# Adapter products in another column order, and filter work moved on VectorE and ScalarE

### What is the reference?

```python
def lora(x, ids, W, bias, A, B):          # x: 128 x 64 x 1024, rank 16, 32 adapters
    result = jnp.einsum('bsd,od->bso', x, W) + bias
    h = jnp.einsum('bsd,brd->bsr', x, A[ids])
    return result + jnp.einsum('bsr,bor->bso', h, B[ids])

def s4d(u, log_dt, C, log_A_real, A_imag, D, length):
    K = kernel_of(log_dt, C, log_A_real, A_imag)      # 64 heads x 1024 taps: exp, sin, cos
    y = irfft(rfft(u, 2 * L) * rfft(K, 2 * L))[..., :L] + u * D
    return y * (arange(L) < length)

x = x + lora(x, ...)
x = x + s4d(x, ...)
```

### What was edited?

`adapters_down` takes column half 1 before half 0 and signals each half (the counts of all waits on `m_h` are adapted); the fourth difference T4, which overwrites part of half 1 of x's low part, waits for the first signal only. On VectorE B is split ahead of `keep_own` and `split_h`, and the filter step of place 0 moves from before them to behind the split of T3. On ScalarE the filter step of place 0 moves from before the seeds c to before the seeds e, and that of place 1 from behind the splits of the next x to before `take_p5(0)`, with all splits of x behind that. At the start the weight sums and T2 of group 0 change places, and in the tail head 2 is written out with the residuals between its states.

```diff
@@ -726,7 +726,7 @@
                 elif t == 0:
                     act.wait_ge(ld_x, 16 * g)
                 if g > 0 and t == 0:
-                    act.wait_ge(m_h, g)
+                    act.wait_ge(m_h, 2 * g)
                     for p in range(2):
                         act.wait_ge(m_p1[p], turns(p, g - 1))
                 if g > 0 and t == HALF:
@@ -762,7 +762,7 @@
                     copy(b_st[rows, c, :, :], b_raw[rows, :, :]).then_inc(c_bhi, 1)
 
             def take_h(g):
-                act.wait_ge(m_h, g + 1)
+                act.wait_ge(m_h, 2 * (g + 1))
                 if g > 0:
                     act.wait_ge(st_x1[1], 16 * g)
                 copy(h_own[:, :], acc[R2:P, H_BANK, :]).then_inc(c_hlow, 1)
@@ -988,7 +988,6 @@
                 split_t(g, "T3")
                 if g == 1:
                     split_even(S1)
-                filter_step(g, 0)
                 seed_c(0, g)
                 seed_c(1, g)
                 out_11(0, g)
@@ -996,16 +995,15 @@
                 out_11(1, g)
                 if g < LAST:
                     split_a(g + 1)
+                filter_step(g, 0)
                 seed_e(0, g)
                 seed_e(1, g)
                 split_t(g, "T4")
+                filter_step(g, 1)
                 if g < LAST:
-                    for t in range(HALF):
+                    take_p5(0, g)
+                    for t in range(NT):
                         split_x(g + 1, t)
-                    take_p5(0, g)
-                    for t in range(HALF, NT):
-                        split_x(g + 1, t)
-                    filter_step(g, 1)
                 else:
                     split_filter(0)
                     split_u_early(0)
@@ -1042,10 +1040,21 @@
             take_state(1, 2)
             split_states(1, 2, 3)
             split_filter(3)
-            for r in range(2, 4):
-                residual_early(r)
-                residual_late(r)
-            for h in range(2, heads):
+            residual_early(2)
+            residual_late(2)
+            take_state(2, 0)
+            residual_early(3)
+            residual_late(3)
+            take_state(2, 1)
+            split_states(2, 0, 2)
+            split_u_early(4)
+            split_u_late(4)
+            take_state(2, 2)
+            split_states(2, 2, 3)
+            split_filter(4)
+            residual_early(4)
+            residual_late(4)
+            for h in range(3, heads):
                 ahead = h + 2 < heads
                 if h < EARLY - 2:
                     split_u_early(h + 2)
@@ -1121,13 +1130,15 @@
                 dve.tensor_tensor(v_raw[:, j, :, :, :], a, b, op).then_inc(c_vsum, 1)
                 dve.wait_ge(c_vsum, count)
 
-            def weight_sums():
-                a11, a22, a21 = v_raw[:, A11, :, :, :], v_raw[:, A22, :, :, :], a21_raw[:, :, :, :]
+            def weight_sum_1():
                 corner_residual(A11, ld_v11, 1)
                 corner_residual(A22, ld_v22, 2)
                 dve.wait_ge(ld_v21, 16)
-                v_sum(S1, a21, a22, ALU.add, 3)
-                v_sum(S3, a11, a21, ALU.subtract, 4)
+                v_sum(S1, a21_raw[:, :, :, :], v_raw[:, A22, :, :, :], ALU.add, 3)
+
+            def weight_sums_3_2():
+                a11 = v_raw[:, A11, :, :, :]
+                v_sum(S3, a11, a21_raw[:, :, :, :], ALU.subtract, 4)
                 v_sum(S2, v_raw[:, S1, :, :, :], a11, ALU.subtract, 5)
 
             def weight_sum_4():
@@ -1194,7 +1205,7 @@
 
             def t4(g):
 
-                dve.wait_ge(m_h, g + 1)
+                dve.wait_ge(m_h, 2 * g + 1)
                 dve.wait_ge(c_t["T2"], g + 1)
                 dve.tensor_tensor(t_source(g, "T4"), x_block(1, 0), t_source(g, "T2"), ALU.subtract).then_inc(c_t["T4"], 1)
 
@@ -1546,15 +1557,16 @@
             split_w(0)
             keep_residual_22()
             split_w(1)
+            weight_sum_1()
             split_a(0)
-            t2(0)
-            weight_sums()
+            weight_sums_3_2()
             split_b(0)
             keep_own(0)
             split_h(0)
             split_v(A11)
             weight_sum_4()
             split_v(A12)
+            t2(0)
             split_v(S2)
             t3(0)
             t4(0)
@@ -1582,16 +1594,19 @@
                 split_t(g, "T2")
                 if g == 1:
                     even_sum_3()
-                filter_step(g, 0)
+                if g == LAST:
+                    filter_step(g, 0)
+                split_b(g)
                 keep_own(g)
                 split_h(g)
-                split_b(g)
                 if g == 1:
                     split_even(S4)
                     split_even(S3)
                 split_t(g, "T3")
                 if g == 1:
                     split_even(S1)
+                if g < LAST:
+                    filter_step(g, 0)
                 split_t(g, "T1")
                 if g < LAST:
                     split_a(g + 1)
@@ -1701,14 +1716,14 @@
                     pe.wait_ge(c_hown, g)
                 if g == 3:
                     pe.wait_ge(c_zt, 1)
-                for c in range(2):
+                for c in (1, 0):
                     for t in range(NT):
                         pe.wait_ge(c_xlo, NT * g + t + 1)
                         for i, m in enumerate((x_hi, x_lo)):
                             mm = pe.matmul(half(acc[:, H_BANK, :], c),
                                            a_st[:, t, c, :, :].rearrange("p k r -> p (k r)"),
                                            half(m[:, t, :], c), start=t == 0 and i == 0, stop=t == NT - 1 and i == 1)
-                mm.then_inc(m_h, 1)
+                    mm.then_inc(m_h, 1)
 
             def plain_products(i, k):
                 r, ii = divmod(i, QT)
```

### What does the profiler show before the change?

How to read it: one execution, slowest core, us unless ns; L and a number is a source line. 1 busy time by engine, 2 the same in 40 slices (tenths; PEclk the granted TensorE clock), 3 DMA queues, 4 the chain that set the end, 5 groups by cost and what they waited for, 6 DMA issues and landing times.

```text
span 1120.5 us, 21549 instructions
## 1 busy us (share of the span) xinstructions
PE 1079.3 (96%) x8088; PEld 1042.4 (93%) x8088; DVE 848.1 (76%) x1263; ACT 716.0 (64%) x1260; POOL 27.4 (2%) x79
## 2 busy tenths in 40 slices
PE   9999898999998999999998999999999999999998
PEld 8899898999998999999898999999989999999997
DVE  6898776677696776787676776877468888888886
ACT  5665535646546646547536646547488888888885
POOL 0000000000000000000000000000000000000000
PEclk9999898999998999999999999999999999999999
DMA  8648657686666877787676877786889797888773
GB/s 300 216 151 293 234 198 236 201 286 222 234 219 221 246 276 228 249 283 223 218 240 204 244 281 239 234 289 206 315 262 336 286 337 292 327 297 344 284 278 132
DMA packets 162586, 284.62 MB, mean 254 GB/s; under 512 B 10739, under 2 KB 125620, under 8 KB 149044
## 3 DMA queue, kind: packets, MB, share of 16 engines
q1 hardware_dynamic: 162484, 283.26, 73.6%
HBM read 193.96 MB, written 89.26 MB: 253 GB/s over the span
## 4 chain that ended last, share of the span: by engine, by line
PE 76%; DVE 12%; ACT 6%; issue 3%; SPq 2%; DMA 1%; DVEq 0%; ACTq 0%
PE acc L1780 28%; PE acc L1940 23%; PE acc L1786 13%; PE acc L1708 4%; PE acc L1752 4%; PE acc L1975 3%; DVE t_lo L1080 1%; ACT L844 1%; DVE b_st L1080 1%; ACT t_hi L686 1%; DVE h_own L1224 1%; DVE h_own L1221 1%; ACT hh L686 1%; ACT L857 1%; DVE t_raw L1199 1%
## 5 line engine op out<-in xcount | busy, mean ns | idle before, releaser
L1080 DVE TENSOR_TENSOR t_lo<-t_raw,t_hi 128x1024 fp32r<-128x1024 f32 x64 | 78.3, 1224 | 113.5 <-ACT t_hi L686 113.0
L686 ACT ACTIVATE acc<-acc 128x512 f32<-128x512 f32 x93 | 53.2, 583 | 143.2 <-PE acc L1786 142.8
L1940 PE MATMUL acc<-u_hi,f_hi 128*128 128x512 f32 (+1 forms) x320 | 128.8, 403 | 0.0
L1780 PE MATMUL acc<-t_hi,v_lo 128*128 128x256 f32 x512 | 123.0, 279 | 0.0
L1780 PE MATMUL acc<-t_hi,v_hi 128*128 128x256 f32 x512 | 122.9, 279 | 0.0
L1780 PE MATMUL acc<-t_hi,w_pair 128*128 128x256 f32 x960 | 122.4, 279 | 0.0
L1940 PE MATMUL acc<-u_lo,f_hi 128*128 128x512 f32 (+1 forms) x320 | 118.3, 370 | 0.0
L1940 PE MATMUL acc<-u_hi,f_lo 128*128 128x512 f32 (+1 forms) x320 | 118.2, 369 | 0.0
L1780 PEld LDWEIGHTS acc<-t_hi,w_pair 128*128 128x128 f32 x960 | 116.9, 188 | 0.0
L1780 PE MATMUL acc<-x_hi,w_pair 128*128 128x256 f32 x720 | 100.7, 295 | 12.6 <-ACT acc L686 12.0
L1780 PEld LDWEIGHTS acc<-x_hi,w_pair 128*128 128x128 f32 x720 | 94.2, 201 | 15.3 <-ACT acc L686 13.8
(11 more groups left out here) (205 smaller groups left out, 2659.5 us busy)
## 6 DMA issues: line engine op xcount, KB each, us to landing
w_pair<-weight_scratch SPq DMA_DIRECT2D x71, 1024.0 KB, 6.0
x_scratch<-x_sb SPq DMA_DIRECT2D x32, 1024.0 KB, 6.2
out<-out_sb SPq DMA_DIRECT2D x63, 512.0 KB, 4.6
x_raw<-x_t SPq DMA_DIRECT2D x15, 2048.0 KB, 11.1
u_raw<-x_scratch SPq DMA_DIRECT2D x14, 2048.0 KB, 12.3
wq_raw<-state_scratch SPq DMA_DIRECT2D x16, 1024.0 KB, 7.6
a_raw<-lora_a SPq DMA_DIRECT2D x128, 64.0 KB, 1.8
b_raw<-lora_b SPq DMA_DIRECT2D x128, 64.0 KB, 2.2
```

Of the source, the lines that this page charges most:

```text
L686: return act.activation(dst, src, ACT.Copy)
L1080: return dve.tensor_tensor(dst, src, r32(hi), ALU.subtract)
L1780: pe.matmul(by_row(bank_part(bank, i)), w[:, k, i, :], hi[:, k, :, :], start=opens and i == 0 and k == 0 and s == 0, stop=False, skip_grou ...
L1940: mm = pe.matmul(bank, w, m, start=first and i == 0, stop=last and i == 2, skip_group_check=onto_closed)
```

### How long did it take before?

| | us |
|---|---|
| median of 3 runs | 1121.76 (1120.92 to 1124.44) |
| the profiled execution | 1122.24, its span 1120.5 |
| TensorE busy | 1079.3 (96%) |
| VectorE busy | 848.1 (76%) |
| ScalarE busy | 716.0 (64%) |
| mean granted clock of TensorE | 0.986 of full speed |

### What happened to the run time?

The edit saved 1.7% of the run time.

The changed kernel takes 1103.78 us (median of 4 runs, 1101.07 to 1105.38) against 1121.63 us before; the ratio is 0.9834, 95% interval 0.9806 to 0.9862. It is faster by 17.9 us.

A forecast was written before the change was run, and what follows sets the result against it. TensorE was taken to bound the kernel, busy 1079.3 of 1120.5 us, with only its idle time to win. Sum: 1121.8 - 30 + 4 - 2.5 + 17 = 1110 us, range 1100 to 1120.

The forecast's parts named there:

- waits for B's low part: Group loop: TensorE idles 18.1 us in 9 waits for the low part of B; the change takes the cause away.
- 12.2 us for the seeds: Group loop: TensorE idles 12.2 us in 9 waits for a ScalarE seed copy; the change takes the cause away.
- removal and residue: TensorE's waits in the group loop: 30 us removed, about 4 left because B's loads and the x1 store still hold ScalarE.
- The cost that was given back: VectorE's output sum frees the next product's bank later: a new TensorE wait of about 2.1 us in 8 groups, 17 us.
- the filter step's 4.4 us: ScalarE's place 1 step ahead of the splits of x delays VectorE's sum by 4.4 less 1.7 us, to 377.5.
- half-run head start of T4: VectorE's fourth difference starts half a run of adapter products earlier; part of the 30 us removed, no size of its own.
- new order at the start and in the tail: Start and tail of the kernel: 2 to 3 us more removed, entered in the sum as 2.5.

### Why was the prediction right, and where its sum was not?

The forecast was 1110 us with a range of 1100 to 1120; 1103.8 us was measured. Direction and range held, the size did not quite: 17.9 us gained for about 11.6 forecast. The forecast 11.6 us were all idle time of TensorE. Of idle time the profiled executions show 7.6 us less; the rest of the gain is busy time, for which the prediction had no term.

**The main cause.** The filter step of place 0 (`filter_step(g, 0)`) no longer stands before the adapter sums and B on VectorE, where B is also split earlier, nor on ScalarE before the seed copies, the copies of partial sums from bank to bank for which TensorE waits. With only this and B's earlier split in the kernel before, it took 1091.4 us (0.9714, interval 0.9677 to 0.9751), more than the whole change gains. TensorE's 18.1 us of waits for B's low part went and its 12.2 us for the seeds fell to 1.8; 2.3 us of new waits for the adapter sums' low part came, and its busy time fell by 10.1 us. The prediction named these waits, and their removal and residue were about right: it took off 30 us and left 4. Its reason for the residue, B's loads and the store of the first layer's output, was not followed. With ScalarE's part alone moved, 1106.3 us, only the seed waits went. What VectorE's step and B's earlier split are worth each was not run apart.

**The step that failed: the sum had no term for the clock.** It counted waits and took the busy time of 1079.3 us as fixed. Of the 19.6 us between the two profiled spans, 7.6 are idle time and 12.0 are busy time of the same 8088 matmuls. The granted clock was at half in six stretches before, and each followed a wait of TensorE; sixteen matmuls took 3.78 us in one of them, against 2.05. After the change one stretch is left. The busy time goes with the waits:

| kernel | idle us | busy us | low stretches |
|---|---|---|---|
| before, with ScalarE's step of place 1 and copy of p5 moved | 59.4 | 1090.5 | 10 |
| before | 41.2 | 1079.3 | 6 |
| before, with ScalarE's step of place 0 moved | 30.6 | 1074.4 | 5 |
| before, with place 0 on both engines and B's split moved | 21.7 | 1069.2 | 3 |
| after | 33.6 | 1067.3 | 1 |
| after, with ScalarE's step of place 1 and copy of p5 put back | 17.6 | 1067.1 | 2 |

It does not go by the sum of the waits alone, as the kernel after shows: its 33.6 us of idle time are, but for three waits of 2.7, 2.3 and 1.9 us, in waits under 1.8 us. A term of 12.0 us would have been in reach, as the profile before had a mean clock of 0.986, and 1.4% of 1120 us is 15.7. That is 2.4 us for each of the five stretches that went, as a mean only: three kernels with none, one and two stretches left had 1067.4, 1067.3 and 1067.1 us.

**The cost that was given back was seen, and nearly sized.** On ScalarE the filter step of place 1 (`filter_step(g, 1)`) and the copy that empties the bank of the product p5 (`take_p5(0, g)`) moved ahead of the splits of x, and VectorE's output sum, which frees the next bank, comes later. The prediction gave it 2.1 us in each of eight groups, 17 us. In the kernel before with these two moved alone, those eight waits were 1.6 to 2.3 us; after the full change they are 0.5 to 1.7 us, 14.3 us in all with three more. These three, about 1.0 us each, are groups where ScalarE has no filter work in place 1. The prediction laid the cost to the filter step's 4.4 us only, and this step of it failed: the copy alone costs as much, because ScalarE waits for TensorE's p5 (3.1 us in one group) with the splits behind it. With only the filter step put back the kernel took 1103.9 us, with both put back 1085.9 us. The filter step ahead of the splits without the copy was not run. So two harmful lines cost 17.8 us here (1103.8 - 1085.9), and 33.5 us (1156.9 - 1123.4, the kernel before beside it) where the old waits stood beside them.

**A term that the sum lacked: the emptying of the taps' bank.** After the change TensorE waits 7.0 us in seven places for which the profile has no releaser; the kernel before has none of these. In the longest, 2.73 us, p5 starts right behind VectorE's copy of the filter taps out of that bank, for which p5 waits by the program, and which stands behind the filter steps in VectorE's list. VectorE, kernel after, and then TensorE:

```profile
339.13 0.69 DVE L1460 SCALAR_TENSOR_TENSOR eg_s<-eg_s 128x512 f32<-128x512 f32 x1 [2.14 <-ACT eg_s L845]
...
343.02 0.41 DVE L1515 COPY k_sb<-acc 8x256 f32<-8x256 f32 x1
343.46 0.16 DVE L1519 SCALAR_TENSOR_TENSOR k_sb<-k_sb,d_sb 1x8 f32<-1x8 f32 x1
...
343.73 2.12 PE L1795 MATMUL acc<-t_hi,w_pair 128*128 128x256 f32 x16 [2.73 <-issue]
```

Three waits of 0.66 us (at 290.3, 441.1 and 687.8 us) end behind the same copy. The moved step of place 0 pushes the place-1 step and this copy later against TensorE: waits without a releaser sum to 1.9 us in four places with ScalarE's part alone moved, and to 7.8 us in eight with VectorE's too. Not all seven are of this kind: one of 1.9 us stands before the product p4, which uses streamed weights. Their load was issued at 530.06 us and took 13.9 us, so it landed at 544.0; p4 started at 544.06.

**The small terms.** The half-run head start of T4, from the new column order of the adapter products, counted as part of the 30 us; it was worth nothing measurable (1102.2 us with the old order in the kernel after). The new order at the start and in the tail was given 2 to 3 us. The second layer takes 301.9 us for 302.4, and the wait for the first adapter sums (2.1 us) is gone, but a wait of 2.3 us for x's low part stands in the second group. The kernel after with ScalarE's place 1 and the copy put back has the new start, tail and column order; the kernel before with only place 0 and B moved lacks them. The first is 5.5 us faster (1085.9 and 1091.4), with 17.6 us idle for 21.7 and 1067.1 busy for 1069.2. Start and tail were not run apart.

Put one behind the other, the measured kernels lead from 1121.6 us to 1091.4 with place 0 and B moved, to 1085.9 with the start, the tail and the column order besides, and to 1103.8 with the two ScalarE items too.

### What carries over to other kernels?

When TensorE bounds a kernel, a wait of 1.8 to 3.6 us, or two shorter ones in a row, can cost more than it shows, since the clock may fall behind it: compare the busy time of the same instructions in two profiles, and count the stretches of low clock before summing waits. In an engine's list, look at each item that can itself wait and at what stands behind it with its data ready; moving side work off one critical chain is worth much, but every new place has a chain of its own. A change of many moves can hold a harmful one: here two lines gave back 17.8 of about 36 us, which showed when they were put back alone.

### What did the runs show of the hardware?

- The half clock comes behind short waits, and not predictably. With ScalarE's place 0 alone moved, a single wait of 1.91 us was followed by it (matmuls 0.41 us long for 0.28), while one of 1.92 us in the same execution was not; in the kernel after one of 2.29 us was; one of 2.73 us there was not, where the clock row stays at 1.00 on both sides:

```profile
341.00:343.70 2.70, 0.00 (x0) 0.01 (x1) 2.53 (x7) 1.28 (x2) 0.00 (x0) 1.00 0.95 393
343.70:353.70 10.00, 9.97 (x85) 10.00 (x86) 6.04 (x10) 9.58 (x19) 0.00 (x0) 1.00 0.76 272
```

- In another kernel of this set (the one with ScalarE's two items back) a wait of the same 2.73 us in the same place was followed by it. Sixteen matmuls took 3.48 us, for 2.12 in the kernel after:

```profile
338.93 3.48 PE L1797 MATMUL acc<-t_hi,w_pair 128*128 128x256 f32 x16 [2.73 <-issue]
```

- The Trainium skill, "TensorE: Matmul & The Clock Gate", section "What's actually happening", calls the number of slow matmuls at the start of a kernel variable from run to run. Here the clock varied between executions of one kernel as a whole too: seven of the kernel before, measured together, ran from 1119.3 us at a mean granted clock of 0.989 to 1132.6 us at 0.976.
- Each change of ScalarE's function table took 1.28 us in every filter step, two for each step. The Trainium skill, "ScalarE: Activation LUTs", section "What ACT_TABLE_LOAD costs", has about 1283 ns for it, and the trace agrees. It is 2.6 of the 4.4 us that the moved steps weigh.
